# Fused graph layer and routed experts on one core: opening loads and first own term rearranged, low parts of two experts made on GpSimd

## The edit

The sync queue waits for the x of group 0 before it issues the load of W1 and those behind it. For group 0 alone the own term is no longer added to the adjacency by VectorE; TensorE adds it as four matmuls of the normalised x with the diagonal matrix into the aggregation's bank. The first layer norm takes the mean itself with a subtraction, so that GpSimd makes neither its negative nor the product with the reciprocal deviation. On TensorE the opening has two and a half `keep_busy` calls, then the transposes of the adjacency, then those of the small weights, and no `keep_busy` between them and the aggregation. In the other groups but the last, GpSimd makes gc_lo of experts 6 and 7, and VectorE those of experts 0 to 5; the semaphores are split to match.

```diff
--- before.py
+++ after.py
@@ -56,6 +56,8 @@
     PAIR = 2
+    BY_DVE = 6
+    BY_POOL = E - BY_DVE
     PARTS = 4
@@ -245,6 +247,7 @@
         lo_ready = sem("lo_ready")
+        pool_lo_ready = sem("pool_lo_ready")
         down_done = sem("down_done")
@@ -361,6 +364,7 @@
             sp.dma_start(adj_sb[:, 0], rows(group[0], adj_rows)).then_inc(adj_in[0], 16)
+            sp.wait_ge(x_in[0], 16)
             sp.dma_start(W1_sb[:], W1).then_inc(W1_landed, 16)
@@ -446,6 +450,10 @@
                 nc.gpsimd.tensor_tensor(ve1[:], mv1[:, :, 1], ln_eps[:], ALU.add).then_inc(ln1_small, 1)
+                if n.k is None and n.c == 0:
+                    pool.wait_ge(ln1_small, 1)
+                    nc.gpsimd.tensor_tensor(rs1[:], ve1[:], half[:], ALU.pow).then_inc(ln1_small, 3)
+                    return
                 nc.gpsimd.tensor_tensor(nm1[:], mv1[:, :, 0], minus[:], ALU.mult).then_inc(ln1_small, 1)
@@ -513,6 +521,14 @@
                                         ALU.subtract).then_inc(route_step, 1)
+
+            def low(i, e):
+
+                if absent(i):
+                    return
+                pool.wait_ge(hi_ready, i.count(E, e + 1))
+                nc.gpsimd.tensor_tensor(gc_lo[:, e % DEPTH, :], gc[:, e % DEPTH, :], gc_hi[:, e % DEPTH, :].bitcast(F32),
+                                        ALU.subtract).then_inc(pool_lo_ready, 1)
@@ -530,7 +546,6 @@
             ln1_rstd(group[0])
-            pool.wait_ge(self_added, NC)
             add_self(nc.gpsimd, pool, group[1])
@@ -551,11 +566,13 @@
             def iteration(i):
-                b, n, f = i.at(-1), i.at(1), i.at(2)
+                a, b, n, f = i.at(-2), i.at(-1), i.at(1), i.at(2)
                 residual(b)
                 ln2_rstd(i)
+                low(a, 6)
+                low(a, 7)
                 gap_first(i)
@@ -565,11 +582,17 @@
             ln2_rstd(group[14])
+            low(group[12], 6)
+            low(group[12], 7)
             gap_first(group[14])
             ln2_rstd(group[15])
+            low(group[13], 6)
+            low(group[13], 7)
             residual(group[15])
+            low(group[14], 6)
+            low(group[14], 7)
@@ -840,8 +863,8 @@
                 for t in range(T):
-                    last = nc.vector.tensor_scalar(xn[:, n.parity, t, :], x_sb[:, n.parity, t, :], nm1[:, t:t + 1],
-                                                   rs1[:, t:t + 1], ALU.add, ALU.mult)
+                    last = nc.vector.tensor_scalar(xn[:, n.parity, t, :], x_sb[:, n.parity, t, :], mv1[:, t, 0:1],
+                                                   rs1[:, t:t + 1], ALU.subtract, ALU.mult)
                 last.then_inc(xn_ready, 1)
@@ -982,8 +1005,12 @@
                     dve.wait_ge(down_done, i.count(E, e + 1 - DEPTH))
+                elif e >= DEPTH:
+                    dve.wait_ge(lo_ready, i.count(BY_DVE, e + 1 - DEPTH))
+                elif e + DEPTH < BY_DVE:
+                    after(dve, lo_ready, i.count(BY_DVE, e + 1 + DEPTH - BY_DVE))
                 else:
-                    after(dve, lo_ready, i.count(E, e + 1 - DEPTH))
+                    after(dve, pool_lo_ready, i.count(BY_POOL, e + 1 + DEPTH - E))
                 nc.vector.tensor_tensor(gc[:, e % DEPTH, :], g_sb[:, e, :], c_bc[:, i.parity, e, :],
@@ -1025,8 +1052,6 @@
             ln1_stat(group[0])
-            dve.wait_ge(pool_const, DIAG)
-            add_self(nc.vector, dve, group[0])
             normalise(group[0])
@@ -1087,8 +1112,6 @@
             z_scale(group[2])
-            low(group[0], 6)
-            low(group[0], 7)
             weigh(group[1], 0)
@@ -1116,11 +1139,9 @@
                 low(b, 5)
-                low(b, 6)
                 z_scale(n)
                 weigh(i, 1)
-                low(b, 7)
                 z_low(n)
@@ -1144,8 +1165,6 @@
             z_centre(group[15])
-            low(group[13], 6)
-            low(group[13], 7)
             z_scale(group[15])
@@ -1167,8 +1186,6 @@
             low(group[14], 5)
-            low(group[14], 6)
-            low(group[14], 7)
             weigh(group[15], 0)
@@ -1194,7 +1211,10 @@
                     return
-                pe.wait_ge(self_added, n.count(NC, NC))
+                if n.k is None and n.c == 0:
+                    pe.wait_ge(adj_in[n.parity], n.loads())
+                else:
+                    pe.wait_ge(self_added, n.count(NC, 0))
                 if n.k is None and n.c > 0:
@@ -1208,10 +1228,17 @@
                 pe.wait_ge(adjT_ready, n.count(GG, GG))
+                own = n.k is None and n.c == 0
+                if own:
+                    pe.wait_ge(pool_const, DIAG)
                 for g in range(GG):
                         last = mm(banks_of(n).agg[:, g * N:(g + 1) * N], xn[:, n.parity, g * NC + c, :],
-                                  adjT[:, g, c, :], c == 0, c == NC - 1)
+                                  adjT[:, g, c, :], c == 0, c == NC - 1 and not own)
+                    for c in range(NC if own else 0):
+                        at = g * N + c * P
+                        last = mm(banks_of(n).agg[:, at:at + P], xn[:, n.parity, g * NC + c, :], diag[:], False,
+                                  c == NC - 1)
                 last.then_inc(agg_ps, 1)
@@ -1305,7 +1332,10 @@
                 with_high(bankY[:], w2_hi[:, e, :], w2_lo[:, e, :], gc_hi[:, e % DEPTH, :], e == 0)
-                pe.wait_ge(lo_ready, i.count(E, e + 1))
+                if e < BY_DVE:
+                    pe.wait_ge(lo_ready, i.count(BY_DVE, e + 1))
+                else:
+                    pe.wait_ge(pool_lo_ready, i.count(BY_POOL, e + 1 - BY_DVE))
                 mm(bankY[:], w2_hi[:, e, :], gc_lo[:, e % DEPTH, :], False, e == E - 1).then_inc(down_done, 1)
@@ -1348,21 +1378,20 @@
-            def keep_busy(bank):
-
-                mm(bank[:], ident[:], ident[:].unsqueeze(1).to_broadcast([P, T, P]), True, True)
+            def keep_busy(bank, tiles=T):
+
+                mm(bank[:, 0:tiles * P], ident[:], ident[:].unsqueeze(1).to_broadcast([P, tiles, P]), True, True)
             keep_busy(bankH[1])
+            keep_busy(bankH[1], T // 2)
+            adj_transposes(group[0], 0)
+            adj_transposes(group[0], 1)
             pe.wait_ge(small_weights, 16 * 3)
             nc.tensor.transpose(bankO[:, 2 * E:2 * E + HC], b1_rows[:], ident[0:HC, 0:HC]).then_inc(small_T_ps, 1)
-            keep_busy(bankH[1])
-            adj_transposes(group[0], 0)
-            adj_transposes(group[0], 1)
-            keep_busy(bankH[1])
             aggregate(group[0])
```

## The computation

```python
def reference(x, adj, ...):              # x: 32 x 256 x 128, adj: 32 x 256 x 256, float32
    n = layernorm(x)
    h = (1.0 + eps) * n + einsum('bnm,bmd->bnd', adj, n)
    x = x + relu(h @ W1 + b1) @ W2 + b2                  # 128 -> 256 -> 128
    t = layernorm(x)                                     # 8192 tokens of 128
    probs = softmax(t @ router_w.T)                      # 8 experts, the best 2, weights rescaled to sum 1
    moe = t
    for e in range(8):                                   # every expert is computed for every token
        moe = moe + combine[:, e:e+1] * (gelu(t @ w1[e] + b1[e]) @ w2[e] + b2[e])
    return x + moe
```

## Where the time went without the edit

| | before |
| --- | --- |
| time, median of 3 runs | 330.93 us (330.49 to 332.93) |
| profiled execution: its time / its span | 332.29 us / 330.4 us |
| granted TensorE clock, mean over the span | 0.994 |
| TensorE matmuls busy | 320.2 us (97%) |
| VectorE busy | 289.2 us (88%) |
| ScalarE busy | 242.2 us (73%) |
| GpSimd busy | 179.1 us (54%) |
| normalised x of group 0 complete (timeline) | 9.99 us |
| gc_lo subtractions on VectorE | 120, 81.5 us in all, 698 ns each |

### Profiler output for the unedited kernel

The page is one execution under the profiler, slowest core; times in us unless marked ns, Lnnn a source line. Parts: engine busy times, 40 slices in busy tenths (PEclk is TensorE's granted clock), DMA queues, the critical chain, the costliest instruction groups (busy, mean ns, idle before and its releaser), DMA issues. The chain is left out here.

```text
span 330.4 us, 6801 instructions
## 1 busy us (share of the span) xinstructions
PE 320.2 (97%) x1719; PEld 264.5 (80%) x1719; DVE 289.2 (88%) x963; ACT 242.2 (73%) x471; POOL 179.1 (54%) x273
## 2 busy tenths in 40 slices
PE   5999999999999999999999999999999999999995
PEld 2668787888888888888888888888888888878685
DVE  2668889999989999998989999898999989979982
ACT  1465788877787878778786888778688777868640
POOL 4639093755829284573919476392837649062200
PEclk9799999999999999999999999999999999999999
DMA  5921519183463817455371836537191744217092
GB/s 160 283 64 46 240 34 327 56 277 112 157 205 88 290 48 240 147 194 175 124 253 37 282 102 194 195 109 248 52 320 52 249 141 165 94 37 262 6 303 54
DMA packets 39946, 53.04 MB, mean 161 GB/s; under 512 B 2506, under 2 KB 31732, under 8 KB 39924
## 3 DMA queue, kind: packets, MB, share of 16 engines
q1 hardware_dynamic: 39696, 52.77, 49.2%
q10 hardware_dynamic: 228, 0.02, 0.1%
HBM read 47.54 MB, written 4.46 MB: 157 GB/s over the span
## 5 line engine op out<-in xcount | busy, mean ns | idle before, releaser
L653 ACT ACTIVATE g_sb<-bankH,mb1T 128x512 f32<-128x512 f32 x128 | 86.4, 687 | 27.4 <-PE bankH L1187 27.0
L987 DVE TENSOR_TENSOR gc<-g_sb,c_bc 128x512 f32<-128x512 f32 x128 | 86.7, 699 | 2.1 <-issue 1.8
L995 DVE TENSOR_TENSOR gc_lo<-gc,gc_hi 128x512 fp32r<-128x512 f32 x120 | 81.5, 698 | 1.9 <-ACT gc_hi L663 1.9
L663 ACT ACTIVATE gc_hi<-gc 128x512 fp32r<-128x512 f32 x120 | 72.9, 631 | 3.1 <-DVE gc L987 1.6
L1187 PE MATMUL bankH<-zT_hi,w_lo 128*128 128x512 f32 x128 | 54.8, 428 | 0.2
L492 POOL TENSOR_TENSOR gap<-top 128x4 f32<-128x4 f32 x14 | 2.9, 210 | 91.3 <-DVE top L930 91.3
L1187 PE MATMUL bankH<-zT_lo,w_hi 128*128 128x512 f32 x128 | 50.5, 395 | 0.0
L1187 PE MATMUL bankH<-zT_hi,w_hi 128*128 128x512 f32 x128 | 50.5, 394 | 0.0
L1187 PE MATMUL bankY<-gc_hi,w_lo 128*128 128x512 f32 x120 | 49.3, 411 | 0.0
L1187 PE MATMUL bankY<-gc_lo,w_hi 128*128 128x512 f32 x120 | 47.4, 395 | 0.0
L1187 PE MATMUL bankY<-gc_hi,w_hi 128*128 128x512 f32 x120 | 47.2, 393 | 0.0
(11 more groups left out here) (147 smaller groups left out, 643.9 us busy)
## 6 DMA issues: line engine op xcount, KB each, us to landing
c_bc<-c_row SPq DMA_DIRECT2D x64, 512.0 KB, 5.7
adj_sb<-in_adj SPq DMA_DIRECT2D x16, 512.0 KB, 7.6
x_sb<-in_x SPq DMA_DIRECT2D x16, 256.0 KB, 6.6
out<-o_sb SPq DMA_DIRECT2D x16, 256.0 KB, 2.3
w_sb<-in_L_ffn_w SPq DMA_DIRECT2D x2, 512.0 KB, 5.8
c_lines<-cT SPq DMA_DIRECT2D x16, 48.0 KB
W_sb<-in_L_gnn_W SPq DMA_DIRECT2D x2, 128.0 KB, 5.5
c_row<-c_whole SPq DMA_DIRECT2D x16, 16.0 KB, 1.4
```

What stands on the lines that cost most here:

```text
L653: nc.scalar.activation(g_sb[:, e, :], bankH[e % 2][:], ACT.Gelu, bias=mb1T[:, e:e + 1]).then_inc(g_ready, 1)
L663: nc.scalar.activation(gc_hi[:, e % DEPTH, :], gc[:, e % DEPTH, :], ACT.Copy).then_inc(hi_ready, 1)
L987: nc.vector.tensor_tensor(gc[:, e % DEPTH, :], g_sb[:, e, :], c_bc[:, i.parity, e, :], ALU.mult).then_inc(gc_ready, 1)
L995: nc.vector.tensor_tensor(gc_lo[:, e % DEPTH, :], gc[:, e % DEPTH, :], gc_hi[:, e % DEPTH, :].bitcast(F32), ALU.subtract).then_inc(lo_read ...
```

## Timing with the edit

The edit cost 4.0% of the run time.

The changed kernel takes 345.37 us (345.06 to 345.54, 4 runs) against 331.5 us for the kernel before in the same comparison: a ratio of 1.040, 95% interval 1.036 to 1.044. It is slower by 14 us, where 1.8 us less were forecast.

The account below looks back on a forecast made before the run. The prediction took TensorE to bound the kernel once it runs. The middle was to give nothing and the opening 1.8 us: 330.9 less 1.8 is 329.1 us, with a range of 327.0 to 331.6.

Parts of the forecast that it names:

- Taking two subtractions from VectorE shortens nothing, it only has to do no harm: Middle of the run: TensorE is busy 100 of 100 us, so two fewer VectorE subtractions per group gain nothing there.
- whether GpSimd would be in time: Each iteration: GpSimd's low parts, 1.75 us each, end near 168.0 and 169.8; TensorE takes the second at 170.43, 0.6 us spare.
- The strongest way to the other side: VectorE holds up GpSimd, 2.3 us per low part; TensorE waits 0.4 us in 14 groups: near 335 us; slower by over 1%: 0.13.
- The gain of the opening: Opening: aggregation starts near 9.0 and ends 2.1 us earlier; 1.5 to 2 us reach the first relu and last to the end.
- a quarter was counted: Group 0's aggregation: four half-size matmuls more add a quarter of the old 2.35 us, 0.6 us, ending near 11.9.
- A further bound: Opening: the transposes of group 1 still wait for its adjacency and GpSimd's additions, until about 12 us.

## Review

### Why the prediction was wrong

- **"Taking two subtractions from VectorE shortens nothing, it only has to do no harm" held, and the harm was looked for in the wrong engine.** With the low part of expert 7 alone on GpSimd the ordinary iteration took 19.06 us, as before. The forecast asked whether GpSimd would be in time. It was: the second low part ended at 154.31 us and TensorE took it at 155.57, and each took 1.29 us, less than the 1.75 that was counted. No price was set on what GpSimd's work does to VectorE. That step failed, and it is the whole of the loss.
- **The main cause: while GpSimd runs a subtraction that reads SBUF, VectorE's operations with two SBUF inputs stand still.** The scaling of z (a VectorE product of 128x512 in the second layer norm), which started 0.05 us behind GpSimd's subtraction, took 1.79 us instead of 0.68 and ended 0.54 us after it. With the low parts of experts 6 and 7 on GpSimd and nothing else changed the kernel took 345.47 us, 1.0389 times before. With two subtractions of the same size on GpSimd whose result nobody uses it took 1.0805 times before; with memsets in the same place, which only write, 1.002 times. So neither GpSimd's being busy nor the handing over is it, and what is left is its reading, as far as a memset, which computes nothing either, can tell. The Trainium skill says this in "SBUF — State Buffer", section "SBUF: two separate sides": a VectorE operation with two SBUF inputs and a GpSimd operation that reads SBUF take a common pair of ports by an exclusive lock, and the one that comes second is fully blocked. The traces agree: 1.1 us more on each of 29 VectorE operations in the changed kernel, none by a memset.
- **The rest of the way to TensorE, in ordinary iterations.** The scaling of z stands ahead of its transposes, of the low part of zT and of the router, and VectorE is busy for 92.86 of 100 us in the middle. Two blocks of 1.1 us less two subtractions of 0.68 put VectorE 0.84 us behind in each iteration, and 0.43 us of idle time ahead of the low part of zT absorb a part. That leaves 0.41 us by this estimate; the ordinary iteration grew from 19.06 to 19.55 us, and half a microsecond in each of the eleven iterations in the middle is 5.5 us. With expert 6 alone on GpSimd, where the block is 0.42 us net, it grew to 19.12 only; with expert 7 alone, whose subtraction met a running weighing and had to wait itself, not at all. TensorE's weight loads waited for the router's input, for z and for the combine weights 23.9 us in sum, 5.5 us before.
- **The lock works in both directions, and this is the other part of the loss.** Three times in the changed kernel a GpSimd product of 32 elements a partition, 0.24 us long, took 2.67 or 2.68 us behind VectorE's unbroken run of two-input operations; the combine weights were late, and each of these three iterations took 1.4 us longer than the ordinary ones, 4.2 us in sum of the 12.8 us by which the profiled span grew. With expert 6 alone on GpSimd the kernel took 1.0227 times before, and three such iterations were 4.1 of the 6.4 us by which the iterations of the profiled run grew; with expert 7 alone, 1.0033 times, there was none. That this is set off by VectorE being late is read from the traces and was not varied by itself. It does explain why moving the low part of zT forward gave nothing: the ordinary iteration fell by 0.15 us, a fourth product was held, and the time stayed (346.09 against 345.47 us).
- **The strongest way to the other side was named, with the wrong engine in it.** It had GpSimd held up by VectorE until TensorE misses the low part, 335 us. The sign was right, by luck: the low parts were never late, and the kernel grew by 13.9 us, not by about 4.
- **The gain of the opening was mis-sized: 1.5 to 2 us forecast, 0.64 us in the trace, and alone 0.9992 times before (0.9972 to 1.0012).** The aggregation did start early (8.84 against 11.68 us, forecast 9.0), but it takes 4.56 us and not 2.95. The own term is four matmuls of half size beside four of full size, so half of the time again, where a quarter was counted: the eight records of before were four matmuls. And the mean granted clock over the aggregation is 0.63 where it was 0.80, as more of it lies in the stretch from 9.3 to 12.7 us at the lower level, 0.50. As an estimate, 2.35 us x 0.80 x 1.5 / 0.63 is 4.5 us, so these two terms are the whole difference. A further bound was mis-sized: GpSimd's additions to group 1's adjacency were to end at about 12 and ended at 13.07, 11.96 before. The load is issued 0.58 us earlier (6.24 against 6.82), yet its data can be worked on from 11.48 us instead of 10.56; the loads of W1 and of group 1's x, held back behind group 0's, now stand right ahead of it, which is the likely reason and was not varied.
- **The sign could be read before.** The kernel before has GpSimd's residual of 128x512 at 1.75 us where it starts inside a weighing (158.37 us), and at 1.29 us where it starts inside VectorE's batch statistics of one input (178.11 us). A GpSimd step of 64 elements takes 2.04 us beside a low part and two weighings of VectorE, 0.61 us elsewhere. These were taken for a price of GpSimd's, to be added to its end; they are one side of a lock whose other side is VectorE's. The two places, in the kernel before:

```profile
158.22 0.74 DVE L987 TENSOR_TENSOR gc<-g_sb,c_bc 128x512 f32<-128x512 f32 x1
158.37 1.75 POOL L477 TENSOR_TENSOR res<-x,z 128x512 f32<-128x512 f32 x1
...
177.95 0.86 DVE L829 BATCH_NORM_STATS2 st<-x_sb 128x6 f32<-128x128 f32 x4
178.11 1.29 POOL L477 TENSOR_TENSOR res<-x,z 128x512 f32<-128x512 f32 x1
```

### What to carry to other kernels

Before work moves from VectorE to GpSimd, list which VectorE operations with two SBUF inputs will run beside it: a GpSimd operation that reads SBUF costs each that it meets up to its own length, 1.1 us here, to save one of 0.68 us. If it must move, put it where VectorE runs operations of one SBUF input (batch statistics, or an input from PSUM) or is already in an operation, and not just ahead of a step that the matmuls wait for. The kernel before shows such company: GpSimd's two additions to the adjacency and two VectorE operations with one input from PSUM ran over each other, and none took longer than elsewhere.

```profile
135.65 1.44 POOL L296 TENSOR_TENSOR adj_sb<-adj_sb,diag 128x256 f32<-128x256 f32 x2 [0.17 <-POOL tilt L494]
...
135.89 0.69 DVE L1004 TENSOR_TENSOR o_sb<-bankO,res 128x512 f32<-128x512 f32 x1
...
136.50 0.68 DVE L852 TENSOR_TENSOR aT_lo<-bankA,aT_hi 128x512 fp32r<-128x512 f32 x1
```

Removing the visible wait behind such a block may only move the loss. Judge by the time, and compare the iterations one by one: a mean over all of them hides three that are 1.4 us longer.

### What was not expected of the hardware

- A short GpSimd operation does not slip in between two VectorE operations that follow each other closely: 0.24 us of work waited 2.4 us through five of them.
- Which of two engines pays is decided by some hundredths of a microsecond. In the kernel before, the same product started at 137.05 us, 0.05 us ahead of VectorE's `chosen`, and took 0.24 us; with expert 6 on GpSimd another started 0.02 us behind it and took 2.68 us.
- A GpSimd memset of 128x1280 (1.17 us) beside two-input operations slowed them by nothing that the trace shows (0.68 us each).
